# Adjacency tiles 16 to 23 packed after the projections; transposed x kept in a ring, residual by transposing it back

**Profiler page.** How to read it: one execution, slowest core, us unless ns; L and a number is a source line. 1 busy time by engine, 2 the same in 40 slices (tenths; PEclk the granted TensorE clock), 3 DMA queues, 4 the chain that set the end, 5 groups by cost and what they waited for, 6 DMA issues and landing times. The chain is left out here.

```text
span 516.2 us, 5411 instructions
## 1 busy us (share of the span) xinstructions
PE 407.2 (79%) x1569; PEld 234.5 (45%) x1582; DVE 316.9 (61%) x801; ACT 164.8 (32%) x481; POOL 236.5 (46%) x226
## 2 busy tenths in 40 slices
PE   5987999978979998687699319497795984399970
PEld 2433444433434443364456117365573752277660
DVE  1103425151450355877997999788996964999930
ACT  2322222221323320032235203434463550223680
POOL 2000000000037125775067778788787777787320
PEclk9998999997989999799799759978998896579995
DMA  9999999999999999999996503887678795757010
GB/s 289 378 413 409 410 412 409 379 321 402 397 412 377 396 394 410 404 407 406 406 338 231 159 7 116 262 272 249 216 243 271 222 311 171 237 185 252 30 40 14
DMA packets 55119, 150.46 MB, mean 291 GB/s; under 512 B 14942, under 2 KB 20062, under 8 KB 55088
## 3 DMA queue, kind: packets, MB, share of 16 engines
q1 hardware_dynamic: 25376, 69.35, 35.0%
q0 software_dynamic: 20640, 59.90, 34.4%
q10 hardware_dynamic: 9072, 20.84, 10.4%
HBM read 137.64 MB, written 21.25 MB: 308 GB/s over the span
## 5 line engine op out<-in xcount | busy, mean ns | idle before, releaser
L469 POOL DMA_INDIRECT arena<-kv_table,near x114 | 126.9, 1113 | 58.6 <-issue 33.8
L545 PE MATMUL bank<-w,xT 128*128 128x512 f32 x256 | 119.3, 611 | 1.6 <-DMA w<-in_L_gnn_Wks_dram 1.6
L598 PE MATMUL bank<-ident,arena 128*128 128x128 f32 x456 | 65.1, 301 | 55.1 <-DVE arena L1042 54.8
L433 POOL DMA_INDIRECT order_table<-rec,rank x32 | 32.5, 1015 | 153.6 <-DVE rank L948 144.4
L598 PEld LDWEIGHTS bank<-ident,arena 128*128 128x128 f32 x456 | 58.5, 157 | 62.9 <-issue 58.7
L996 DVE TENSOR_TENSOR row<-arena,bank 128x1024 f32<-128x1024 f32 (+5 forms) x34 | 65.8, 1935 | 21.6 <-DMA arena<-kv_table,near 16.6
L861 DVE TENSOR_TENSOR arena<-arena,ident 128x128 f32<-128x128 f32 x32 | 9.2, 287 | 110.6 <-DMA arena<-in_adj_dram 110.6
L521 PE MATMUL bank<-arena,digit 128*128 128x512 bf16 x243 | 65.3, 411 | 12.1 <-DVE arena L861 11.2
L583 PE MATMUL bank<-w,xT 128*128 128x512 f32 x128 | 67.9, 656 | 6.3 <-DVE lg L1027 5.3
L545 PEld LDWEIGHTS bank<-w,xT 128*128 128x128 f32 x256 | 48.1, 198 | 50.9 <-issue 50.9
L1042 DVE TENSOR_TENSOR arena<-arena,pr 128x1536 f32<-128x1536 f32 (+2 forms) x48 | 67.0, 1422 | 1.1
(11 more groups left out here) (87 smaller groups left out, 337.7 us busy)
## 6 DMA issues: line engine op xcount, KB each, us to landing
arena<-in_adj_dram SPq DMA_DIRECT2D x128, 512.0 KB, 18.1
kv_table<-row ACTq DMA_DIRECT2D x32, 512.0 KB, 7.4
row_x<-in_x_dram ACTq DMA_DIRECT2D x31, 128.0 KB, 7.1
arena<-kv_table,near POOLq DMA_INDIRECT x114, 5.5
w<-in_L_gnn_Wks_dram SPq DMA_DIRECT2D x2, 256.0 KB, 4.1
w<-in_L_gnn_Wvs_dram SPq DMA_DIRECT2D x2, 256.0 KB, 4.9
w<-in_L_gnn_Wqs_dram SPq DMA_DIRECT2D x2, 256.0 KB, 17.7
wo_sb<-in_L_gnn_Wo_dram SPq DMA_DIRECT2D x1, 512.0 KB, 8.3
```

Source lines behind the costliest of these rows:

```text
L433: nc.gpsimd.indirect_dma_start(order[:, :], bass.IndirectOffsetOnAxis(ap=rank[:, i:i + 1], axis=0), rec[:, i, :], None).then_inc(order_out ...
L469: nc.gpsimd.indirect_dma_start(gathered(t)[:, a, :], None, kv[:, :], bass.IndirectOffsetOnAxis(ap=near[:, place, 1 + a:2 + a], axis=0), bo ...
L545: last = nc.tensor.matmul(banks[KV + 2 * (n % 2) + j][:], xT[:, n % 2, c, :], w[:, c, j * HK:(j + 1) * HK], start=(c == 0), stop=(c == DC ...
L598: last = nc.tensor.matmul(banks[OT_PS[t % 2]][:, k * P:(k + 1) * P], v[:, a, HK + k * P:HK + (k + 1) * P], ident[:], start=(a == 0 and k = ...
```

**Old kernel.**

- median of three executions: 517.02 us
- the profiled execution's own time: 517.99 us
- its span: 516.2 us
- mean granted clock of TensorE: 0.897
- TensorE busy: 407.2 us (79%)
- VectorE busy: 316.9 us (61%)
- ScalarE busy: 164.8 us (32%)
- GpSimd busy: 236.5 us (46%)
- moved by DMA: 150.46 MB

**Task.**

```python
adj = jnp.maximum(adjacency_matrix, jnp.eye(n, dtype=adjacency_matrix.dtype))
keys = jnp.einsum('nj,hjk->hnk', node_matrix, Wks)
queries = jnp.einsum('nj,hjk->hnk', node_matrix, Wqs)
values = jnp.einsum('nj,hjk->hnk', node_matrix, Wvs)
atts = jnp.einsum('hqk,hmk->hqm', queries, keys) / key_dim ** 0.5
atts = atts - 1e+16 * (1.0 - adj)[None, :, :]
atts = jax.nn.softmax(atts, axis=-1)
gnn = jnp.einsum('hqm,hmk,hko->qo', atts, values, Wo)
x = _layernorm(x + gnn, axis=-1)
```

**Modification.** Tiles 0 to 15 are packed between the projections, tile t behind projection 1 + 9t/8 rounded down (2 + 5t/4 before); tiles 16 to 23 after the projections. The matmuls that count places for the sort come behind projection 20, and the lists of the first half behind the scan of tile 19. The transposed x of the sorted tiles goes to a ring of eight in the part of the weights' tile that held the K and V weights. The residual is added to the output bank by transposing that back (two 128 x 128 transposes) instead of a matmul of the gathered x with the identity, so the gathered x is free once it has been transposed. Two x tiles instead of four are gathered before the wait for the stored table.

```diff
-    EARLY = 20
-    BETWEEN = 4
+    EARLY = GT
+    BETWEEN = 8
+    PLACES_AT = 20
+    LISTS_AFTER = 19
+        def kept(t):
+
+            u = t % (2 * SIDES)
+            first = u % SIDES * D
+            return w[:, u // SIDES, first:first + D].rearrange("p (c q) -> p c q", c=DC)
+
-            return [t for t in range(EARLY) if n == (2 + 5 * t // 4 if t < GT else 22 + 2 * (t - GT))]
+            return [t for t in range(EARLY) if n == 1 + 9 * t // 8]
                 if t >= RING:
-                    pool.wait_ge(y_ps, t - RING + 1)
+                    pool.wait_ge(xqT_ps, t - RING + 1)
-            for t in range(SIDES):
+            for t in range(2):
                 fetch_x(t)
-                if t == GT + 2:
+                if t == GT:
                     pe.wait_ge(rank_ok, 1)
-                if GT in scans(n):
+                if n == PLACES_AT:
                     pe.wait_ge(sort_consts, 4)
-                    pe.wait_ge(keys_ok, GT + 1)
+                    pe.wait_ge(keys_ok, GT)
                     places(0)
-                    last = nc.tensor.matmul(banks[Q_PS + t % 2][:], xT[:, 0, c, :], w[:, c, 2 * HK:],
+                    last = nc.tensor.matmul(banks[Q_PS + t % 2][:], kept(t)[:, c, :], w[:, c, 2 * HK:],
                                             start=(c == 0), stop=(c == DC - 1))
-                nc.tensor.matmul(banks[Y_PS][:, 0:D], ident[:], xq(t), start=True, stop=False)
+                for c in range(DC):
+                    nc.tensor.matmul(banks[Y_PS][:, c * P:(c + 1) * P], kept(t)[:, c, :], ident[:],
+                                     start=(c == 0), stop=False, is_transpose=True)
-                nc.scalar.copy(xT[:, 0, :, :], banks[XQ_PS][:, 0:D].rearrange("p (c q) -> p c q", c=DC)).then_inc(xqT_ok, 1)
+                if t >= 2 * SIDES:
+                    act.wait_ge(y_ps, t - 2 * SIDES + 1)
+                nc.scalar.copy(kept(t), banks[XQ_PS][:, 0:D].rearrange("p (c q) -> p c q", c=DC)).then_inc(xqT_ok, 1)
-                if t + 1 < T:
+                if t + 1 < T and t != GT - 1:
                     itself(t + 1)
             for t in range(EARLY):
                 scan(t)
-                if t == GT - 1:
-                    count_degrees(0)
-                if t == GT:
-                    find_places(0)
-            lists(0)
+            count_degrees(0)
+            find_places(0)
+            itself(GT)
             for t in range(EARLY, FIRST_LATE):
                 scan(t)
+                if t == LISTS_AFTER:
+                    lists(0)
```

**After the run.** Slower: a run takes 2.0% more time than it did.

The kernel became slower: 526.98 us median (526.33 to 529.66, 4 runs) against 516.66 us for the kernel before on the same chip. The ratio is 1.0205, 95% interval 1.0161 to 1.025, that is 10.3 us. The profiled execution took 527.24 us with a span of 525.5 us; the kernel before had 517.99 and 516.2 us. The engines have no more work than before: VectorE 316.6 us busy against 316.9, GpSimd 236.9 against 236.5, TensorE 395.3 against 407.2 (the residual alone is 12.5 instead of 19.9), 150.46 MB moved in both. So the time is in waits.

What follows compares the result with a forecast made beforehand. Adjacency loads and TensorE alternate as limits during the projections, then a TensorE-VectorE chain: 180 + 35 = 215 us to the sparse stage, 6 us late, of which 4 us were let through; predicted 521 us, range 511 to 527.

Steps and rivals of the forecast that it cites:

- Projections end near 180 us, 8 us gained: Projection stage: tile 15's data lands near 126, fourteen projections of about 3.65 us follow, ending near 180 against 188.3 us.
- 35 us from there to the first score, 20 before: Between projections and sparse stage: packs, maxima, two decodes, lists and diagonal together take 35 us, so scores start near 215.
- The forecast decode of 7.7 us: Behind the projections: each of two decodes, for four tiles each, takes 7.7 us, with maxima of 1 us counted separately.
- I let 4 us through: Sparse stage: it starts 6 us late, part is taken up later, and 4 us reach the kernel's end.
- VectorE's slack: Later in the sparse stage: VectorE, 17.39 busy of 20, has a little room to take up part of the delay.
- The DMA shortfall: Around 190 to 200 us: the DMA engines, without slack later (share 1.02), lose some microseconds of work.
- The residual and the earlier release of x are off the path: Residual by two transposes and earlier release of x: claimed to be off the path; no separate size given.

**Why the prediction was right in direction and wrong in size.**

The main cause of the loss: tiles 16 to 23 instead of only 20 to 23 are scanned and decoded behind the projections, in one chain of TensorE and VectorE, and the sparse stage waits for its end: its first score comes 7.7 us later (216.03 instead of 208.34). With the new order alone, put into the kernel before, it took 528.19 us (ratio 1.0207, the whole change 1.0205); with the old order and the rest of the change, and four early x gathers, 516.19 us (ratio 1.0002).

- **Projections end near 180 us, 8 us gained.** It was 182.3, 6 us gained. Tile 15 was packed at 126.8 us without a wait for its data, which was to land near 126. The 14 projections left took 3.8 us each instead of 3.65, part of it two waits of 0.2 and 1.1 us for x tiles. Mechanism right, 2.4 us off. In three other executions with the same order up to there the projections ended at 183.3, 183.5 and 185.6 us, so this one is the best of four and the gain over the 188.3 before is 3 to 6 us.
- **35 us from there to the first score, 20 before.** It was 33.7 us, with the decode of tiles 16 to 19 (6.9 us) and the lists (0.9 us) between the packs and TensorE waiting 6.78 us for them, as forecast. The forecast decode of 7.7 us already contained the maxima of 0.9 us, which the sum counts once more for each batch; against that, the second batch of scans took 9.2 us instead of 8. The errors nearly cancel: the first score was to come at 215 and came at 216.03 us, which is luck in part. By the prediction's own numbers 215 is 6.7 us late and not 6.
- **"I let 4 us through."** The prediction let 4 of the 6 us by which the sparse stage would start late reach the end, and had VectorE's slack take up part. This step failed. The end came 9.2 us late in the profiles, 10.3 us in the medians, for a start 7.7 us late. The step took the 2.6 us in 20 in which VectorE was idle (17.39 busy, from 240 to 260 us) for slack. Most of them belong to a wait of 2.41 us for an adjacency tile that ended at 241.96 us, and a tile's load waits for the pack of the tile two before it, which belongs to the same chain. When the chain is late, the loads are late too, and the waits come again: from the first score to the last tile's diagonal both kernels take 67 us with VectorE idle for about 11.8 us, 5.4 us of it in waits for adjacency tiles before and 9.2 us after. The DMA shortfall that the step also counted, at 190 to 200 us, came from 200 to 220 us (242 GB/s), but filling it with gathers that start 9.2 us earlier left the kernel at 526.28 us.
- **What does take up idle time.** When the two decodes were moved behind the first score, so that the packs and with them the loads came early, VectorE's waits for adjacency tiles fell from 9.2 to 0.2 us and the kernel took 522.92 us. The first score came 11.3 us earlier and the end 4.1 us, as 14 us of decodes then stand in VectorE's full stage. So the stage has two limits: the loads if the packs are late, VectorE's work if they are early. The DMA engines were nearly full in this stage before the change, after it and here (shares of 1.01, 0.97 and 0.96), and no run shows what the waits would be with early packs and nothing more on VectorE.
- **From 7.7 to 9 or 10 us.** The pack of tile 24 was 10.8 us late, more than the first score, and the waits of VectorE for tiles 26 and 27 grew from 0 and 2.98 to 2.58 and 4.24 us. The load of tile 27 was issued 7.2 us later (224.6 instead of 217.4 us) and also landed more slowly, 16.9 us after its issue instead of 14.4. GpSimd, which issues without a pause from its wait for arena room on, passed that on to the second order (9.9 us late). No run isolates these last 2 us; they are read from the two traces.
- **The residual and the earlier release of x are off the path.** Right: ring, residual and earlier release together measured a ratio of 1.0002. TensorE even needs less for the residual, 12.5 us for 64 transposes against 19.9 us for the 64 matmuls with the gathered x.
- **Two early x gathers instead of four** were not weighed in the prediction. With the old order they cost 0.4% (519.88 against 517.38 us), since TensorE reaches the third x tile before it has landed. In the whole change TensorE comes to that tile only at 213.5 us and does not wait, so the cost is hidden.

**What to carry to other kernels.**

Idle time of an engine is a reserve only if what ends it does not depend on the work that you make late. Follow such a wait one step further, to what released the load: here that was an earlier pack of the same chain, and the delay went through whole. Before work is moved from a stage in which an engine idles (in the changed kernel VectorE waited 42 us for the projections) to the seam between two stages, add up everything that comes with it on the other engines: four packs of 2.25 us saved on TensorE brought a 7 us decode and its maxima onto the path.

**What the runs showed of the hardware.**

- A small operation in line on one engine can stop another for long: a diagonal of 0.28 us behind a decode and lists held TensorE for 6.78 us (VectorE, which had the longer work, lost 2.62 us by it), and an x gather issued 10 us later (199.3 instead of 189.2 us) held a pack and 2 us of the kernel's time.
- TensorE's granted clock fell around such holes: the first pack after a data wait of 6.76 us took 3.59 us (at 112.83 us), those after it 1.75 to 1.97 us; the clock of the window from 100 to 120 us was 0.83, and 1.00 in the next.
- Filling the DMA engines from 242 to 404 GB/s over 20 us changed the time by nothing that the intervals show, since what was moved earlier was not what the chain waited for.
- A load that has to wait shows it at the engine that issues it. The Trainium skill says in "DMA: Bandwidth & Descriptors", section "Anatomy of one DMA — SWDGE (gpsimd) path", that DMA engines do not wait on semaphores and that any such wait happens on the issuing sequencer before dispatch. The trace agrees for the adjacency loads, which SyncE issues: their waits stand in SyncE's queue, 86.8 us in 10 waits for packs against 62.2 us in 6 before.
